# Mamba scan kernel: the second direction's last states, its sums and its tail rearranged over the engines

## The chip, the cores and the metric

One Trainium2 chip, all 8 cores, one launch. Each core works on 8 of 64 images, and each reads all the expert weights for itself. The metric is the time of the slowest core in device microseconds, the median of several runs. The cores don't exchange data inside the kernel.

## The reference

```
h = tokens(x)                      # 16x16 patches times a quantised weight, then quantised: 288 tokens x 192 per core
# attention part: a state space layer ("mamba") in both directions over the 36 tokens of an image
u, z = split(layernorm(h) @ in_w.T);  u = silu(conv(u));  dt, B, C = split(u @ xproj_w.T);  dt = softplus(dt @ dt_w.T + dt_b)
for each of 16 states n:           # per channel (384) and image
    hst = hst * exp(dt * A[n]) + (dt * u) * B[n]      # over the tokens, forward or backward
    y  += hst * C[n]
out = (y + u * D) * silu(z) @ out_w.T                 # both directions, then joined by proj_w
h = layernorm(h + x + combined @ proj_w.T + proj_b)
# expert part: 64 experts, 192 -> 768 -> 192, fed by softmax mixtures of an image's tokens
h = layernorm(h + experts(h))
```

All of it is float32 except the patch weights and the three-way bf16 split by which rows of B and C are spread over the partitions.

## The kernel before

Four stages follow each other, each a block with a barrier at its end (line 585 is the mixer's): `patch_stage`, `mixer_stage`, `route_stage`, `expert_stage`. The change lies in `mixer_stage` and in one count of `expert_stage`.

**Layout of the mixer.** Channels are 3 chunks of 128 partitions; T = 288 tokens are the columns. A tile of W = 864 columns holds three chunks. VectorE scans in *units* of 864 columns, 32 in all. Units 0 to 16 take one state n with its three channel chunks (units 0 to 15 are the first direction, unit 16 is state 0 of the second). The other 15 states of the second direction are grouped by threes: `three(u)` gives t (0 to 4) and the chunk c (0 to 2), and a unit takes three states of one chunk. Units 17 to 19 are t = 0, and units 29 to 31 are t = 4. I call c = 0, 1, 2 the first, second and third unit of a three.

**One unit.** ScalarE makes the decay exp(dt A) (line 932, three instructions). The input dt u B is made in PSUM, by VectorE as a product (`state_in`, line 1168), or, for each third unit of a three, by TensorE (`spread_in`, line 707): ScalarE makes diagonal matrices that hold B (`make_diag`, line 962), and TensorE multiplies the turned dt u by them. VectorE scans (line 1189) into one of a ring of `flow` tiles. GpSimd multiplies `flow` by the rows of C (`z`, line 1052 or 1056). TensorE adds the product into the y banks by an identity matrix: `add_y` (line 716), and in the threes `add_chunk` (line 741), where the three states' parts of 288 columns go to the same chunk of y, 6 matmul instructions in a first or third unit and 12 in a second, whose chunk straddles two banks (the trace has two instructions for each float32 `matmul` of the code, the order of instructions further down one). `spread_rows` (line 693) lays the next three's B rows into the B bank once the second unit was scanned. A scan also waits until the sum that frees its `flow` tile was made.

**Order on TensorE around the change.** In the loop over u: `spread_in` at second units, `spread_rows` at third ones, then `add_chunk(u - 1)`, then output products (residual at line 759, `out_product` at line 764) as the table `OUTPUT_UNITS` says, one or two a unit. These belong to the first direction and wait for nothing new. Then the tail: the products of the second direction's chunk 0 wait for `gate_chunk(0)` (line 1210), the sums of units 30 and 31 wait for GpSimd and VectorE, and each chunk is gated on VectorE before its four output products (72 rows x 192 columns each).

**VectorE's and GpSimd's tail.** Unit 31's product with C is cut in three: chunk part 0 on GpSimd (line 1100), parts 1 and 2 on VectorE (line 1231). Then come the gates and the statistics of the output rows (line 119). The barrier follows.

**ScalarE.** The SiLU of the second gate (`silu_kept`, line 860, with a table load ahead and one behind) stands after unit 21.

**SP.** It issues the weight loads of the 32 expert pairs, 2304 KB each, in an order written by hand. Eleven slots hold pairs 0 to 10. Pairs 0 to 7 are loaded before or during the mixer. Pair 8's slot lies over the mixer's dt, u and diagonal tiles: its first weights and FIRST_PART of its second come when both first gates are made, the rest when the last decay and the last `spread_in` are done. Pairs 9 and 10 are issued by the route stage after the barrier (line 155), and every later load waits for a slot that the experts freed.

## Time and profile before

| what | value |
| --- | --- |
| median of 3 runs | 362.51 us (361.92 to 364.3) |
| the profiled execution's own time | 362.48 us |
| its span, slowest core (core 4) | 360.6 us |
| spans of the other cores | 355.6 to 359.4 us |
| the mixer's barrier on core 4 | about 184.7 us |

Busy share of the span on core 4: TensorE 85%, VectorE 55%, ScalarE 36%, GpSimd 24%. HBM is read at 246 GB/s over the whole span. The span runs from the first to the last instruction of the core; the time outside it is 1.9 us. A row of the timeline merges neighbours of one kind: "3.80 ... x2" is two scans back to back.

### The profile page before, as it was taken

To read this page: it belongs to the slowest core of one execution; us is meant where nothing else is said; L and a number is where in the kernel's file an instruction comes from. 1 tells how busy PE (TensorE), PEld (TensorE's weight loads), DVE (VectorE), ACT (ScalarE), POOL (GpSimd) and SP (SyncE) were. 2 spreads that over 40 slices of the span, in tenths; PEclk is the share of its full clock that TensorE was granted. 3 is DMA by queue.
4 is the path that set the end of the run, shared out by engine and by line. 5 is a ranking of instruction groups with operands and counts; after the bars stand their busy time and mean duration, and the time that the engine had idled before them with its cause. 6 is when DMAs were issued, how large, how long until landed. Compare 5 with 4: busy or idle time off the path is not lost. (4 is left out here: it accounts for less than half of the span.)

```text
span 360.6 us, 6361 instructions; the slowest of 8 cores (355.6 to 360.6 us)
## 1 busy us (share of the span) xinstructions
PE 307.7 (85%) x2571; PEld 191.0 (53%) x2571; DVE 198.4 (55%) x315; ACT 128.8 (36%) x301; POOL 86.0 (24%) x70
## 2 busy tenths in 40 slices
PE   1799999957887988999989999999999949679992
PEld 1674578633433546878777254454444425546561
DVE  4999966899999999989755111221112111010113
ACT  1111154789999779897133200000100000000013
POOL 1000023025789986666511000000000000000000
PEclk9999999955999999999998799999999969999999
DMA  7999500999999272541239699999999999999970
GB/s 189 322 328 230 131 2 9 293 308 341 331 352 329 81 238 49 125 155 49 84 97 298 225 298 318 345 338 337 342 346 342 333 356 337 316 321 337 349 279 25
DMA packets 13077, 89.13 MB, mean 247 GB/s; under 512 B 1708, under 2 KB 2476, under 8 KB 4664
## 3 DMA queue, kind: packets, MB, share of 16 engines
q1 hardware_dynamic: 12892, 88.62, 76.8%
q8 instruction: 20, 0.33, 0.4%
q10 hardware_dynamic: 156, 0.11, 0.1%
q14 instruction: 9, 0.07, 0.1%
HBM read 88.49 MB, written 0.24 MB: 246 GB/s over the span
## 5 line engine op out<-in xcount | busy, mean ns | idle before, releaser
L1189 DVE TENSOR_TENSOR_SCAN flow<-decay,psum 128x864 f32<-128x864 f32 x32 | 62.2, 1951 | 2.1 <-PE psum L707 1.1
L1633 ACT ACTIVATE mix_flat<-psum 128x192 f32<-128x192 f32 x16 | 5.3, 330 | 138.4 <-PE psum L1573 138.4
L1677 DVE TENSOR_TENSOR mix_flat<-psum,owner 128x288 f32<-128x288 f32 x16 | 7.3, 457 | 75.4 <-PE psum L1581 75.4
L932 ACT ACTIVATE decay<-first_late,a_neg 128x280 f32<-128x280 f32 x96 | 43.5, 520 | 10.4 <-DVE flow L1189 6.9
L1052 POOL TENSOR_TENSOR flow<-flow,c_rows 128x864 f32<-128x864 f32 x17 | 34.3, 2019 | 14.3 <-DVE flow L1189 12.9
L716 PE MATMUL psum<-flow,ident 128*128 128x432 f32 x68 | 31.2, 584 | 4.3 <-POOL flow L1052 4.2
L1278 PE MATMUL psum<-early_slots,xs_flat 128*16 128x384 f32 x252 | 33.7, 520 | 0.2 <-DMA middle_slot<-in_experts 0.2
L1659 DVE COPY rows<-psum 128x384 f32<-128x384 f32 x16 | 8.9, 558 | 42.9 <-PE psum L1278 37.2
L1581 PE MATMUL psum<-mix_flat 128*72 128x192 f32 x128 | 24.3, 334 | 7.2 <-ACT mix_flat L1633 7.2
L1573 PE MATMUL psum<-early_slots,rows 128*32 128x192 f32 x504 | 25.8, 328 | 4.9 <-DMA early_slots<-in_experts 4.9
L741 PE MATMUL psum<-flow,ident 128*128 128x288 f32 (+1 forms) x120 | 25.5, 356 | 0.1
L150 PE MATMUL psum<-ident 128*128 128x128 f32 x198 | 24.5, 276 | 1.0 <-PEq L585 1.0
L1581 PEld LDWEIGHTS psum<-mix_flat 128*72 128x72 f32 x128 | 17.1, 143 | 15.0 <-ACT mix_flat L1633 13.2
L150 PEld LDWEIGHTS psum<-ident 128*128 128x128 f32 x198 | 22.1, 142 | 2.7 <-issue 2.4
L1573 PEld LDWEIGHTS psum<-early_slots,rows 128*32 128x32 f32 x504 | 17.7, 110 | 9.9 <-issue 6.9
L716 PEld LDWEIGHTS psum<-flow,ident 128*128 128x128 f32 x68 | 12.8, 206 | 15.5 <-issue 8.4
L741 PEld LDWEIGHTS psum<-flow,ident 128*128 128x128 f32 x120 | 18.4, 190 | 4.4 <-POOL flow L1056 1.4
L1278 PEld LDWEIGHTS psum<-early_slots,xs_flat 128*16 128x16 f32 x252 | 9.3, 100 | 18.5 <-issue 18.2
L421 PE MATMUL psum<-early_slots,tok_wT 128*128 128x504 bf16 (+1 forms) x90 | 18.4, 339 | 0.0
L1168 DVE TENSOR_TENSOR psum<-first_late,psum 128x864 f32<-128x864 f32 x16 | 17.0, 1061 | 1.2 <-PE psum L661 0.7
L1573 PE MATMUL psum<-late_slots,rows 128*32 128x192 f32 x192 | 12.5, 369 | 5.6 <-DMA late_slots<-in_experts 5.6
L280 ACT ACTIVATE f_size<-psum,tok_ab,wq_scale 128x252 f32<-128x252 f32 (+2 forms) x10 | 5.5, 599 | 30.8 <-PE psum L425 30.8
(243 smaller groups left out, 492.1 us busy)
## 6 DMA issues: line engine op xcount, KB each, us to landing
early_slots<-in_experts SPq DMA_DIRECT2D x42, 1152.0 KB, 29.5
late_slots<-in_experts SPq DMA_DIRECT2D x11, 1152.0 KB, 24.2
middle_slot<-in_experts SPq DMA_DIRECT2D x6, 1152.0 KB, 28.7
early_slots<-in_x_rest SPq DMA_DIRECT2D x3, 1512.0 KB, 19.1
w_slot<-in_experts SPq DMA_DIRECT2D x2, 1152.0 KB, 36.4
late_slots<-in_experts SPq DMA_DIRECT2D x2, 768.0 KB, 35.8
early_slots<-in_x_rest SPq DMA_DIRECT2D x2, 756.0 KB, 18.7
pack<-in_pack SPq DMA_DIRECT2D x1, 1201.5 KB
```

Of the source, the lines that this page charges most:

```text
L150: nc.tensor.transpose(bank(mem, k, 128), mem.ident, mem.ident)
L421: nc.tensor.matmul(wide, mem.tok_wT[:, kc, 0:WIDE], x[:, kc, :], start=kind == 0 and kc == 0, stop=kind == 2 and kc == KC - 1)
L716: last = nc.tensor.matmul(bank(mem, Y_BANK[d] + a, HALF), mem.ident, half(flow(u), a), start=u == 0, stop=n == NS - 1, skip_group_check=True)
L741: last = nc.tensor.matmul(bank(mem, Y_BANK[1] + a, high - low, 128, low - a * HALF), mem.ident, flow(u)[:, at + low:at + high], start=Fals ...
L932: last = nc.scalar.activation(images(chunk(mem.decay[u % DECAYS], k))[:, :, live], images(chunk(mem.dt[d], c))[:, :, live], ACT.Exp, scale ...
L1052: nc.gpsimd.tensor_tensor(chunks(flow(u)), chunks(flow(u)), mem.c_row[u % C_ROWS].unsqueeze(1).broadcast_to([128, CH, T]), ALU.mult).then_ ...
L1168: nc.vector.tensor_tensor(chunks(in_psum(u)), source, row, ALU.mult).then_inc(in_made, 1)
L1189: nc.vector.tensor_tensor_scan(tile[:, order], mem.decay[u % DECAYS][:, order], in_psum(u)[:, order], 0.0, ALU.mult, ALU.add).then_inc(sca ...
L1278: last = nc.tensor.matmul(bank(mem, UP_BANK + g % 2, HID // 2)[row:row + 2 * IMAGES], mem.xs[:, pair, k, :], mem.w1_slots[pair % W1_SLOTS] ...
L1573: last = nc.tensor.matmul(bank(mem, DOWN_BANK, D)[32 * e:32 * (e + 1)], mem.hidden[:, c * 32:(c + 1) * 32], mem.w2_slots[(2 * g + e // 2) ...
L1581: last = nc.tensor.matmul(sums(mem, i), mem.share[:, i * BLK:(i + 1) * BLK], mem.ys, start=False, stop=g == FOURS - 1, skip_group_check=True)
L1659: nc.vector.tensor_copy(mem.up_out, bank(mem, UP_BANK + g % 2, HALF_HID)).then_inc(copied, 1)
```

## The change

- **State inputs.** `SPREAD_THREES` is 4 where `THREES` is 5: for units 29, 30 and 31 VectorE makes all three inputs, so the fifth `spread_in` and the fifth set of diagonals go.
- **Sums.** Where `added_before(u)` holds (units 17, 19, 20, 22, 23, 25, 26, 28, 29 and 30), GpSimd adds part 0 of the product to part 1 right behind the product, and TensorE sums parts 1 and 2 alone.
- **Outputs.** At first units (20, 23, 26, 29) the output products stand ahead of `add_chunk`; one that was at unit 28 stands at unit 29.
- **Tail.** `gate_chunk(0)` stands ahead of the last scan, all four products of chunk 0 ahead of the sum of unit 30, and `gate_chunk(1)` between VectorE's two parts of the last product.
- **SiLU.** The second gate's SiLU stands after unit 28.
- **Ninth pair.** The second weights of pair 8 come in three parts: 288 KB with the first weights, 432 KB after the fourth `spread_in`, 432 KB after the last decay. The small diagonals move from `dtu1` into `first_late`, and the first set of them no longer waits for unit 16's input.

```diff
--- before.py
+++ after.py
@@ -52,7 +52,7 @@
 SLOTS = EARLY + MIDDLE + LATE
 W1_SLOTS = SLOTS + 1
 
-FIRST_PART = 3 * T
+FIRST_PART, SECOND_PART = 2 * T, 5 * T
 BLOCKS = ((0, 96), (96, 224), (224, T))
 HOLD_FIRST, HOLD_SECOND, HOLD_LAST = {4: 20, 3: 20}, {4: 20, 3: 20}, (20, 6, 4)
 LAST_CHUNKS = 2
@@ -482,8 +482,9 @@
 PE_LAZY = {3: (2,), 4: (3, 4), 5: (5,), 12: (6, 7), 13: (8,)}
 WHOLE_UNITS = NS + 1
 THREES = (2 * NS - WHOLE_UNITS) // CH
+SPREAD_THREES = THREES - 1
 SHORT_RING = 20
-OUTPUT_UNITS = tuple(range(NS + 2, 2 * NS - 2)) + (NS + 4, NS + 7, NS + 10, NS + 12)
+OUTPUT_UNITS = {18: 1, 19: 1, 20: 2, 21: 1, 22: 1, 23: 2, 24: 1, 25: 1, 26: 2, 27: 1, 28: 1, 29: 2}
 SKIP_UNITS = {8: ((0, 0),), 10: ((0, 1),), NS: ((1, 0), (1, 1))}
 
 
@@ -532,6 +533,10 @@
 
             return divmod(u - WHOLE_UNITS, CH)
 
+        def added_before(u):
+
+            return u < UNITS - 1 and (three(u)[1] != 1 or u == UNITS - 2)
+
         def states(t):
             return range(WHOLE_UNITS - NS + CH * t, WHOLE_UNITS - NS + CH * (t + 1))
 
@@ -579,7 +584,7 @@
 
         def in_psum(u=0):
 
-            at = B_BANK if u >= WHOLE_UNITS and three(u)[1] == 1 else IN_BANK
+            at = B_BANK if u >= WHOLE_UNITS and three(u)[0] < SPREAD_THREES and three(u)[1] == 1 else IN_BANK
             return mem.psum[:, at * BANK:at * BANK + W]
 
         with nc.Block() as block:
@@ -616,9 +621,10 @@
                     sp.wait_ge(z_made, WHOLE_UNITS + CH * (t - 1))
                     load_c(t)
 
+                sp.wait_ge(spread_in_made, SPREAD_THREES)
+                load_w2_part(sp, mem, w, EARLY + MIDDLE, slice(FIRST_PART, SECOND_PART), loaded)
                 sp.wait_ge(decayed, UNITS)
-                sp.wait_ge(spread_in_made, THREES)
-                load_w2_part(sp, mem, w, EARLY + MIDDLE, slice(FIRST_PART, W2_COLS), loaded)
+                load_w2_part(sp, mem, w, EARLY + MIDDLE, slice(SECOND_PART, W2_COLS), loaded)
 
             @block.tensor
             def _(pe):
@@ -728,7 +734,7 @@
                     else:
 
                         pe.wait_ge(gated, 2 + c)
-                    for k in range(CH):
+                    for k in range(1 if added_before(u) else 0, CH):
                         if u == UNITS - 1:
                             if k == 0:
                                 pe.wait_ge(third_z_made, 1)
@@ -789,7 +795,7 @@
                         spread_b(u + 1)
                     if u + 1 < WHOLE_UNITS:
                         spread_c(u + 1)
-                    if u >= WHOLE_UNITS and three(u)[1] == 1:
+                    if u >= WHOLE_UNITS and three(u)[1] == 1 and three(u)[0] < SPREAD_THREES:
                         spread_in(three(u)[0])
                     if u == WHOLE_UNITS - 1:
                         spread_rows(0)
@@ -804,22 +810,26 @@
                     if u == NS - 1:
 
                         turn_last_chunk()
+                    early = u > WHOLE_UNITS and three(u)[1] == 0
+                    if early:
+                        for _ in range(OUTPUT_UNITS[u]):
+                            first_output(outputs)
+                            outputs += 1
                     if u > WHOLE_UNITS:
                         add_chunk(u - 1)
                     elif u > 0:
                         add_y(u - 1)
                     for skipped in SKIP_UNITS.get(u, ()):
                         add_skip(*skipped)
-                    for _ in range(OUTPUT_UNITS.count(u)):
-                        first_output(outputs)
-                        outputs += 1
+                    if not early:
+                        for _ in range(OUTPUT_UNITS.get(u, 0)):
+                            first_output(outputs)
+                            outputs += 1
                 assert outputs == (1 + CH) * NBLK
 
-                for i in range(2):
+                for i in range(NBLK):
                     out_product(1, 0, i)
                 add_chunk(UNITS - 2)
-                for i in range(2, NBLK):
-                    out_product(1, 0, i)
                 add_chunk(UNITS - 1)
                 for c in range(1, CH):
                     for i in range(NBLK):
@@ -952,7 +962,6 @@
                     if t == 0:
                         act.wait_ge(turn_kept, 1)
                         act.wait_ge(turn_made, 2)
-                        act.wait_ge(in_made, WHOLE_UNITS)
                         act.wait_ge(c_saved, 16)
                     else:
                         act.wait_ge(spread_in_made, t)
@@ -1026,11 +1035,11 @@
                         keep_turned()
                     if u == WHOLE_UNITS:
                         make_diag(0, (0, 1, 2))
-                    if u > WHOLE_UNITS and three(u)[1] == CH - 1 and three(u)[0] + 1 < THREES:
+                    if u > WHOLE_UNITS and three(u)[1] == CH - 1 and three(u)[0] + 1 < SPREAD_THREES:
                         make_diag(three(u)[0] + 1, (0, 1))
-                    if u > WHOLE_UNITS and three(u)[1] == 0:
+                    if u > WHOLE_UNITS and three(u)[1] == 0 and three(u)[0] < SPREAD_THREES:
                         make_diag(three(u)[0], (2,))
-                    if u == NS + 5:
+                    if u == UNITS - 4:
                         silu_kept()
                         act.preload_act_table(ACT.Exp)
 
@@ -1053,7 +1062,11 @@
                                                 mem.c_row[u % C_ROWS].unsqueeze(1).broadcast_to([128, CH, T]), ALU.mult).then_inc(z_made, 1)
                     else:
                         wait_c(pool, three(u)[0])
-                        nc.gpsimd.tensor_tensor(flow(u), flow(u), c_rows(three(u)[0]), ALU.mult).then_inc(z_made, 1)
+                        step = nc.gpsimd.tensor_tensor(flow(u), flow(u), c_rows(three(u)[0]), ALU.mult)
+                        if added_before(u):
+                            chain.settle(pool, step)
+                            step = nc.gpsimd.tensor_tensor(chunk(flow(u), 1), chunk(flow(u), 0), chunk(flow(u), 1), ALU.add)
+                        step.then_inc(z_made, 1)
 
                 def lower_parts(d):
 
@@ -1169,7 +1182,7 @@
 
                 def spread_by_pe(u):
 
-                    return u >= WHOLE_UNITS and three(u)[1] == CH - 1
+                    return u >= WHOLE_UNITS and three(u)[1] == CH - 1 and three(u)[0] < SPREAD_THREES
 
                 def scan(u):
                     if spread_by_pe(u):
@@ -1218,18 +1231,20 @@
                 for u in range(UNITS):
                     if not spread_by_pe(u):
                         state_in(u)
+                    if u == UNITS - 1:
+                        gate_chunk(0)
                     scan(u)
 
                     if u in (NS + 2, NS + 3):
                         gate(u - NS - 2)
 
-                gate_chunk(0)
                 ve.wait_ge(scanned, UNITS)
                 wait_c(ve, THREES - 1)
                 for k in range(1, CH):
                     tile = chunk(flow(UNITS - 1), k)
                     nc.vector.tensor_tensor(tile, tile, chunk(c_rows(THREES - 1), k), ALU.mult).then_inc(last_z_made, 1)
-                gate_chunk(1)
+                    if k == 1:
+                        gate_chunk(1)
                 gate_chunk(2)
                 row_stats(nc, mem, ve, out_psum, out_made, 1)
 
@@ -1547,7 +1562,7 @@
 
                 def w2_loads(pair):
 
-                    return pair // SLOTS + (2 if pair % SLOTS == EARLY + MIDDLE else 1)
+                    return pair // SLOTS + (3 if pair % SLOTS == EARLY + MIDDLE else 1)
 
                 def down(g):
                     pe.wait_ge(hidden_ready, g + 1)
@@ -1727,7 +1742,9 @@
             buffers[x] = first_late[:, k * W:(k + 1) * W]
         buffers["xd1"], buffers["dt1"] = first_late[0:XD, 4 * W:4 * W + T], first_late[:, 4 * W + T:]
         assert 5 * W + T == PAIR_COLS and 4 * W >= W1_COLS + FIRST_PART
-        buffers["diag_rest"] = first_late[:, W1_COLS + FIRST_PART:4 * W + T]
+        assert W1_COLS + SECOND_PART == 4 * W + T
+        buffers["diag_first"] = first_late[:, W1_COLS + FIRST_PART:W1_COLS + FIRST_PART + CH * 96]
+        buffers["diag_rest"] = first_late[:, W1_COLS + FIRST_PART + CH * 96:4 * W + T]
         packout = sum(PACKOUT.values())
         buffers["packout"] = first_late[0:DH, 0:packout]
         buffers["tok_raw"] = first_late[:, packout:packout + 2 * PIXELS].rearrange("p (a k) -> p a k", a=2)
@@ -1737,7 +1754,6 @@
         buffers |= parts(buffers["pack128"], PACK128)
 
         buffers["xproj_wT"] = buffers["dtu1"][:, 0:2 * CH * XD]
-        buffers["diag_first"] = buffers["dtu1"][:, 2 * T:]
         buffers["b_turned"] = buffers["a_log"][:, 0:len(BLOCKS) * NS]
         with ExitStack() as before:
             allocate(nc, before, buffers, {
```

On TensorE, one three in the middle of the second direction (the sums of units 20, 21 and 22, the output products and the spreading of the next B rows), before:

```order
L741 MATMUL psum<-flow,ident 128x288 x3
L764 MATMUL psum<-mix_wT,gate 72x192
L693 MATMUL psum<-split,pick 128x288
L693 MATMUL psum<-split,pick 128x224
L693 MATMUL psum<-split,pick 128x64
L693 MATMUL psum<-split,pick 128x288
L741 MATMUL psum<-flow,ident 128x144 x6
L764 MATMUL psum<-mix_wT,gate 72x192
L741 MATMUL psum<-flow,ident 128x288 x3
L764 MATMUL psum<-mix_wT,gate 72x192 x2
```

And after:

```order
L747 MATMUL psum<-flow,ident 128x288 x2
L770 MATMUL psum<-mix_wT,gate 72x192
L699 MATMUL psum<-split,pick 128x288
L699 MATMUL psum<-split,pick 128x224
L699 MATMUL psum<-split,pick 128x64
L699 MATMUL psum<-split,pick 128x288
L747 MATMUL psum<-flow,ident 128x144 x6
L770 MATMUL psum<-mix_wT,gate 72x192 x3
L747 MATMUL psum<-flow,ident 128x288 x2
```

The sums of units 20 and 22 have two instructions' columns instead of three (288, x2 for x3), that of unit 21 is as it was (144, x6), and the two output products that stood behind unit 22's sum stand ahead of it.

On TensorE, the tail from the sum of unit 29 on, before (ahead of these rows stand the fifth `spread_in`, six rows of line 707, and ahead of them one output product and unit 28's sum):

```order
L741 MATMUL psum<-flow,ident 128x288 x3
L764 MATMUL psum<-mix_wT,gate 72x192 x2
L741 MATMUL psum<-flow,ident 128x144 x6
L764 MATMUL psum<-mix_wT,gate 72x192 x2
L741 MATMUL psum<-flow,ident 128x288 x3
L764 MATMUL psum<-mix_wT,gate 72x192 x8
```

And after (no `spread_in` stands ahead; the first row is unit 27's sum):

```order
L747 MATMUL psum<-flow,ident 128x144 x6
L770 MATMUL psum<-mix_wT,gate 72x192 x3
L747 MATMUL psum<-flow,ident 128x288 x4
L770 MATMUL psum<-mix_wT,gate 72x192 x4
L747 MATMUL psum<-flow,ident 128x144 x4
L747 MATMUL psum<-flow,ident 128x288 x3
L770 MATMUL psum<-mix_wT,gate 72x192 x8
```

The outputs of units 28 and 29 stand together (x3), then the sums of units 28 and 29 (288, x4), all four products of chunk 0, unit 30's sum (144, x4 for x6), unit 31's sum and the last eight products.

On VectorE, the last three units and the tail, before:

```order
L1168 TENSOR_TENSOR psum<-dtu,psum 128x864
L1189 SCALAR_TENSOR_TENSOR flow<-decay,psum 128x864
L1168 TENSOR_TENSOR psum<-dtu,psum 128x864
L1189 SCALAR_TENSOR_TENSOR flow<-decay,psum 128x864 x2
L1210 TENSOR_TENSOR gate<-psum,gate 128x288
L1231 TENSOR_TENSOR flow<-flow 128x288 x2
L1210 TENSOR_TENSOR gate<-psum,gate 128x288 x2
L119 BN_STATS stats<-psum 72x6 x4
```

And after:

```order
L1181 TENSOR_TENSOR psum<-dtu,psum 128x864
L1202 SCALAR_TENSOR_TENSOR flow<-decay,psum 128x864
L1181 TENSOR_TENSOR psum<-dtu,psum 128x864
L1202 SCALAR_TENSOR_TENSOR flow<-decay,psum 128x864
L1181 TENSOR_TENSOR psum<-dtu,psum 128x864
L1223 TENSOR_TENSOR gate<-psum,gate 128x288
L1202 SCALAR_TENSOR_TENSOR flow<-decay,psum 128x864
L1245 TENSOR_TENSOR flow<-flow 128x288
L1223 TENSOR_TENSOR gate<-psum,gate 128x288
L1245 TENSOR_TENSOR flow<-flow 128x288
L1223 TENSOR_TENSOR gate<-psum,gate 128x288
L119 BN_STATS stats<-psum 72x6 x4
```

There is an input product ahead of every scan (line 1181), the first gate stands ahead of the last scan (1202), and the second between the two products with C (1245).

## Rows read from the trace of the kernel before

**Rows 1.** The cores: span and mean granted TensorE clock

```profile
core 4: 360.6 us, clock 0.957
core 6: 359.4 us, clock 0.958
```

**Rows 2.** The chain that ended last: start, us, what

```profile
267.96 41.52 DMA early_slots<-in_experts
...
320.98 31.13 DMA late_slots<-in_experts
```

**Rows 3.** Busy time by stretch, core 4: then granted clock, DMA share, GB/s

```profile
120.00:130.00 10.00, 8.67 (x34) 4.67 (x33) 9.69 (x8) 6.50 (x16) 9.74 (x9) 1.00 0.62 185
176.00:185.00 9.00, 7.47 (x45) 6.20 (x46) 4.27 (x14) 0.00 (x0) 1.34 (x4) 1.00 0.21 72
200.00:205.00 5.00, 4.51 (x33) 1.20 (x27) 0.56 (x1) 0.00 (x0) 0.00 (x0) 0.70 0.44 159
310.00:352.00 42.00, 37.54 (x451) 25.41 (x448) 5.07 (x19) 2.33 (x8) 0.00 (x0) 1.00 0.95 318
```

**Rows 4.** Waits from 138 to 186 us: total, times, longest

```profile
DVE psum L1168 <- PE psum L693: 1.2, 3, 0.5
DVE flow L1189 <- PE psum L707: 1.1, 2, 0.8
```

**Rows 5.** Timeline of VectorE: start, us, instruction, [idle before it]

```profile
150.48 1.06 DVE L1168 TENSOR_TENSOR psum<-dtu,psum 128x864 f32<-128x864 f32 x1 [0.38 <-PE psum L693]
...
157.39 1.95 DVE L1189 TENSOR_TENSOR_SCAN flow<-decay,psum 128x864 f32<-128x864 f32 x1 [0.78 <-PE psum L707]
...
172.36 3.80 DVE L1189 TENSOR_TENSOR_SCAN flow<-decay,psum 128x864 f32<-128x864 f32 x2
176.07 0.43 DVE L1210 TENSOR_TENSOR gate<-psum,gate 128x288 f32<-128x288 f32 x1
176.42 1.42 DVE L1231 TENSOR_TENSOR flow<-flow 128x288 f32<-128x288 f32 x2
178.94 0.46 DVE L1210 TENSOR_TENSOR gate<-psum,gate 128x288 f32<-128x288 f32 x1 [1.10 <-PE psum L741]
...
183.16 1.28 DVE L119 BATCH_NORM_STATS2 stats<-psum 72x6 f32<-72x192 f32 x4 [1.49 <-PE psum L764]
```

**Rows 6.** Timeline of TensorE

```profile
152.39 1.72 PE L741 MATMUL psum<-flow,ident 128*128 128x288 f32 x6
153.95 0.81 PE L764 MATMUL psum<-mix_wT,gate 128*72 128x192 f32 x4
155.25 0.79 PE L707 MATMUL psum<-dtu,dtu_turned 96*128 96x192 f32 x4 [0.48 <-ACT first_late L962]
155.87 1.49 PE L707 MATMUL psum<-first_late,dtu_turned 128*128 128x256 f32 x8
...
177.27 1.63 PE L741 MATMUL psum<-flow,ident 128*128 128x144 f32 x12
...
181.01 2.76 PE L764 MATMUL psum<-mix_wT,gate 128*72 128x192 f32 x16
```

**Rows 7.** Timeline of GpSimd

```profile
73.10 0.41 POOL L1061 CAST split<-first_late 32x288 bf16<-32x288 f32 x1 [11.58 <-DVE first_late L1130]
73.58 0.42 POOL L1062 CAST split<-first_late 32x288 bf16<-32x288 f32 x1
...
148.33 4.00 POOL L1056 TENSOR_TENSOR flow<-flow,c_rows 128x864 f32<-128x864 f32 x2 [1.06 <-DVE flow L1189]
...
176.36 0.80 POOL L1100 TENSOR_TENSOR flow<-flow 128x288 f32<-128x288 f32 x1
```

**Rows 8.** GpSimd, costliest forms: busy us, mean ns

```profile
L254 POOL TENSOR_TENSOR phi_sq<-pack 96x128 f32<-96x128 f32 x1 | 3.0, 2991 | 42.0 <-DMA b<-in_b 42.0
```

**Rows 9.** Timeline of ScalarE

```profile
146.65 1.28 ACT L860 ACT_TABLE_LOAD   x1
...
150.18 1.37 ACT L932 ACTIVATE decay<-first_late,a_neg 128x280 f32<-128x280 f32 x3
```

**Rows 10.** Timeline of SP: the first load behind the barrier

```profile
184.70 0.33 SPq L155 DMA_DIRECT2D late_slots<-in_experts  x1
```

**Rows 11.** The first up products on TensorE, core 4

```profile
198.27 5.10 PE L1278 MATMUL psum<-early_slots,xs_flat 128*16 128x384 f32 x24
```

**Rows 12.** The same on core 6

```profile
197.42 2.78 PE L1278 MATMUL psum<-early_slots,xs_flat 128*16 128x384 f32 x24
```

## The prediction

> **What bounds the kernel now.** I read the cores first [rows 1]: core 4 is the slowest at 360.6 us, and its profiled execution took 362.48 us, 1.9 us more than the span. The median of the runs is 362.51, so a sum made on this execution stands for the median as it is.
>
> Then the chain that ended last [rows 2]: from 268 us to 352 us it is mostly weight transfers, and the windows show why: from 310 to 352 us the DMA engines are 95% busy at 318 GB/s [rows 3]. The experts are bound by the stream of weights. What starts this stream is the mixer's barrier: pairs 9 and 10 are issued at 184.70 us [rows 10], right behind it, and the slots of the first pairs come free only when the first expert products run, at 198 us. No load of the stream can start sooner by anything else. So each microsecond by which the barrier comes earlier moves the route stage, the stream and the end alike, and the change is worth what it moves the barrier at 184.70.
>
> Before the barrier VectorE sets the pace. From unit 17 on it works back to back except for short waits [rows 4]: 1.2 us in three waits for `spread_rows` (line 693) and 1.1 us in two for `spread_in` (line 707). The long one of these is 0.78 us at unit 25 [rows 5], and TensorE was itself waiting for ScalarE's diagonals just before [rows 6], because the SiLU with its two table loads stood there: 3.5 us from 146.65 to 150.18 [rows 9]. After the last scan (172.36 + 3.80 = 176.16 us) a tail of 8.28 us follows to the end of the statistics (183.16 + 1.28 = 184.44) in which VectorE mostly waits for TensorE, 1.10, some 1.8 and 1.49 us [rows 5].
>
> **The change part by part.** *Sums with an addition on GpSimd.* A sum of a first or third unit takes 1.72 us for six instructions [rows 6], so with four it takes 1.72 x 4/6 = 1.15. GpSimd pays a part addition of 288 columns, which I take as 0.80 (line 1100, same size and kinds) plus 0.07 for waiting for its own product, the gap between 73.10 + 0.41 and 73.58 [rows 7]. Its two products take 4.00 us [rows 7], so a three costs it 6.0 + 2 x 0.87 = 7.8 us, under VectorE's 8.0 (two input products of 1.09 with their gap and three scans of 1.95). What the form costs in place is not shown, so both ends: 0.42 us (the cast of 288 columns, [rows 7]) and 2.99 us (the costliest addition-like product, 96x128, [rows 8]). I take 0.80, since that row is the same operation on the same tiles.
>
> *What is late next.* The third unit's scan needs `spread_in`, and this now stands behind the sum of the three before, which waits for GpSimd. For unit 25: products of units 21 and 22 from 148.33 to 152.33, addition to 153.20, sum to 154.35, `spread_in` 2.11 (155.25 to 157.36, [rows 6]) to 156.46. VectorE comes there at 150.48 - 0.33 + 1.09 + 1.99 + 1.09 + 1.95 = 156.3 (the pitch of input product and scan in front of it). So 0.2 us of wait stay where 0.78 stood. The `spread_rows` waits shrink from 0.4 to some 0.05, as TensorE comes there 0.3 to 0.6 us sooner. The outputs ahead of the sums fill the time in which TensorE waits for GpSimd, two of them 0.81 us [rows 6]; this is why the sum is not late for its own sake. The wait of 0.34 us at unit 19 stays: it is the first `spread_in`, which still waits for the diagonals and these for the skip's sum. Of the removable 2.0 us (1.2 + 0.78) I count 1.6 as gone.
>
> *SiLU after unit 28.* 3.5 us on ScalarE beside two scans with inputs; the last decay then ends some 6.4 us after scan 27, and scan 31 starts 9.5 us after it. Covered. The SiLU is done about 4 us before the first gate.
>
> *Unit 31's input on VectorE.* +1.1 us (1.06 and the gap, [rows 5]), on the path. It takes the fifth `spread_in` off TensorE and its diagonals off ScalarE, which no longer held anyone there.
>
> *Tail.* `gate_chunk(0)` ahead of the last scan: +0.43 us [rows 5]. It waits for unit 29's sum: scan 29's end + 2.02 + 0.87 + 1.15 + hand-overs = 4.1 us, and VectorE comes there after 1.09 + 1.99 + 1.09 = 4.2. Tied, 0.1 us allowed. So the last scan ends at 176.16 - 1.6 + 1.1 + 0.43 + 0.1 = 176.2 us, as before. Behind its end E: first product with C 0.71 (1.42 for two), second gate to E + 1.2; sum of unit 31, parts 0 and 1 to E + 2.4, part 2 (made by E + 1.95) to E + 3.0; third gate to E + 3.45 beside the products of chunk 1, which end at E + 4.35 (2.76 for eight products, rows 6, so 1.38 for four); chunk 2's to E + 5.75; statistics 0.67 later, as before (181.01 + 2.76 = 183.77 against 184.44). That is 6.4 against 8.28 us. The sum of unit 30 (1.63 before for 12 instructions, [rows 6]) runs under the last scan's end and no longer stands between gates: GpSimd hands it over at about E - 0.8.
>
> *Ninth pair in three parts.* No byte more, one more issue on SP (0.33 us each, [rows 10]), and all three are issued by 171 us when the queue has little else: nothing. The diagonals in another place: nothing.
>
> *Sum.* -1.6 + 1.1 + 0.43 + 0.1 on the scans and 6.4 - 8.28 = -1.88 behind them: -1.85, of which I take 1.8: barrier at 182.9, the profiled execution at 360.7 us.
>
> **Two rules of the skill.** GpSimd does the product of 864 columns in 2.02 us [rows 7] where VectorE's row of that size has 1.06 [rows 5]. The Trainium skill (GPSIMD Engine Reference, 4.1 Engine selection) says that additions on a tile belong on VectorE, GpSimd being about twice as slow with two inputs. The trace agrees on the ratio. By that rule the ten additions would stand on VectorE, at 0.43 us each for 288 columns [rows 5]: 4.3 us on the path, 365.0 in place of 360.7. VectorE bounds this stretch and GpSimd doesn't, so here the slower engine is the cheaper one.
>
> TensorE holds 1.00 of its clock from 120 to 130 us, where it is busy 8.67 of 10 us, and from 176 to 185, with gaps [rows 3]. The Trainium skill (TensorE: Matmul & The Clock Gate, What's actually happening) says that the clock is gated by how busy the engine has been recently. By that rule a lighter TensorE speaks against this change; what it would cost is the fourth rival below, from rows.
>
> **The rivals.**
> 1. *Nothing comes through.* The stalls removed on VectorE come back as waits for GpSimd's longer work, and the earlier tail is eaten by the first load's landing. For: GpSimd goes from 6.0 to 7.8 us of 8.0 in a three. Against: what its rows add up to above. If half of the 1.88 us stays away and 0.5 us more of waits remain: -0.4, 362.1 us.
> 2. *Slower: GpSimd becomes the bound.* If product, settling and addition cost more than 0.87 by d, the chain through units 19, 22 and 25 to the third scans and the one through unit 29 to the first gate each lengthen by d, 4d in all. The gain is gone from d = 0.45, so an addition of 1.25 us decides it. At the upper end of 2.99 us, d = 2.2 and the time is 360.7 + 8.8 = 369.5 us; at 1.5 us it is 363.5. Against: the row of 0.80.
> 3. *The first up products.* On core 4 they take 5.10 us [rows 11], at a clock between the two levels (0.70 in 200 to 205 us, [rows 3]), on core 6 2.78 at full clock [rows 12], and on core 4 the freed slots come late: 159 GB/s there [rows 3]. If the moved stage runs at 2.4 GHz on core 4, it gains up to 2.3 us more, but core 6, which had none of it, is the slowest then at 359.4 + 1.9 - 1.8 = 359.5 us. If core 6 falls to half clock instead, 361.9.
> 4. *The mixer's tail at 1.2 GHz.* TensorE's 5.7 us of sums and products behind E would take 5.10/2.78 = 1.83 times as long [rows 11, 12]: +4.7, 365.4 us. Against: full clock in 120 to 130 and 176 to 185.
>
> **How the numbers follow.** Forecast 0.62; nothing comes through 0.13; GpSimd bound 0.07; first up products 0.15, both ways; tail at half clock 0.03. About 1%, 3.6 us, is what a measurement of this kernel can tell from no change. The forecast is half of that. Faster by over 1% needs the third rival and 0.6 us more than my sum: 0.10. Slower by over 1% needs an addition over 2 us or the fourth rival: 0.06. The other 0.84 lie within. The range goes from 358.9 (third rival with every removable wait gone) to 362.9 (rival 1 with a core at the half clock, or the second with an addition near 1.35 us).
>
> **What would show it.** Right: the product with C and the addition behind it on GpSimd 2.02 and 0.80 us; unit 25's wait near 0.2 us and those for line 699 under 0.1; the last scan ending within 0.5 us of 176.2; statistics ending 6.4 us behind it; SP's first load behind the barrier at 182.9; the last expert stretch as long as before. Wrong: an addition over 1.2 us, the last scan later than 177, a tail over 7.5 us, or an end that doesn't move with the barrier.

## The result and the profile after

The changed kernel takes 361.44 us (median of 16 runs, 360.18 to 362.97) against 362.51: the ratio is 0.9957 with a 95% interval from 0.9938 to 0.9976, so 1.56 us less (362.51 x 0.0043; 0.9 to 2.2). The two medians themselves differ by 1.07 us, which lies within that interval. Either is inside 1%. The profiled execution took 362.37 us, one of the slower ones, on core 0 with a span of 360.5 us.

In the profiled execution the barrier hardly moved: on its slowest core, core 0, the statistics end at 184.32 us and SP's first load behind the barrier stands at 184.58, where core 4 had 184.44 and 184.70 before (182.9 was forecast for the load). The spans of the two are 360.5 and 360.6 us.

```profile
184.58 0.33 SPq L155 DMA_DIRECT2D late_slots<-in_experts  x1
```

The total hides two things of opposite sign. I use one measure from here on, the *mixer time*: from the start of unit 16's input product to the end of the output statistics, which doesn't depend on when the core began. Before, it is 129.64 to 184.44 us on core 4, 54.80 us, and 54.77 to 54.84 on all eight cores. The prediction's sum means 52.95. After, it is different on each core:

```
core          0      1      2      3      4      5      6      7
before    54.80  54.83  54.80  54.79  54.80  54.84  54.77  54.80
after     54.00  54.13  54.35  54.30  54.35  55.63  54.02  55.68
```

The mean is 54.56, so in this execution only 0.24 us came through of 1.85, and two cores are slower than before. The timeline of VectorE on core 0 after (start, us, instruction, [idle before it and who ended it]) shows where:

```profile
146.91 3.80 DVE L1202 TENSOR_TENSOR_SCAN flow<-decay,psum 128x864 f32<-128x864 f32 x2
150.84 1.06 DVE L1181 TENSOR_TENSOR psum<-dtu,psum 128x864 f32<-128x864 f32 x1
...
155.02 3.92 DVE L1202 TENSOR_TENSOR_SCAN flow<-decay,psum 128x864 f32<-128x864 f32 x2
...
173.26 1.06 DVE L1181 TENSOR_TENSOR psum<-dtu,psum 128x864 f32<-128x864 f32 x1
175.20 0.46 DVE L1223 TENSOR_TENSOR gate<-psum,gate 128x288 f32<-128x288 f32 x1 [0.88 <-PE psum L747]
175.57 1.94 DVE L1202 TENSOR_TENSOR_SCAN flow<-decay,psum 128x864 f32<-128x864 f32 x1
177.55 0.46 DVE L1245 TENSOR_TENSOR flow<-flow 128x288 f32<-128x288 f32 x1
178.82 0.46 DVE L1223 TENSOR_TENSOR gate<-psum,gate 128x288 f32<-128x288 f32 x1 [0.81 <-PE psum L747]
```

Up to the input of unit 31 the forecast holds: where unit 25 waited 0.78 us [rows 5], units 24 and 25 now stand back to back (3.92 us for two scans against 3.80 without any wait: 0.12 us), and the input of unit 23 follows 0.13 us behind scan 22 where 0.38 stood. Then the first gate waits 0.88 us for TensorE and the second 0.81. TensorE on the same core:

```profile
170.12 1.24 PE L747 MATMUL psum<-flow,ident 128*128 128x288 f32 x4
173.17 1.99 PE L747 MATMUL psum<-flow,ident 128*128 128x288 f32 x4 [1.81 <-POOL flow L1068]
175.71 2.10 PE L770 MATMUL psum<-mix_wT,gate 128*72 128x192 f32 x8 [0.55 <-DVE gate L1223]
177.64 1.14 PE L747 MATMUL psum<-flow,ident 128*128 128x144 f32 x8
```

The sums of units 28 and 29 are of one size, and on this core the first takes 1.24 us and the second 1.99. Between them the engine stood idle for 1.81 us, waiting for GpSimd's addition of unit 29; before the change the fifth `spread_in` ran there. The windows of core 0 give the reason for the 1.99 (PE busy first, then at the end of the row granted clock, DMA share, GB/s):

```profile
168.00:172.00 4.00, 3.22 (x19) 2.24 (x17) 3.90 (x4) 3.95 (x6) 3.77 (x3) 1.00 0.00 0
172.00:174.00 2.00, 0.83 (x3) 0.63 (x4) 1.97 (x2) 0.79 (x1) 1.73 (x3) 0.88 0.69 181
174.00:176.00 2.00, 1.45 (x4) 0.62 (x3) 1.12 (x3) 0.00 (x0) 1.92 (x2) 0.50 0.10 40
176.00:178.00 2.00, 2.00 (x11) 1.69 (x11) 1.97 (x2) 0.00 (x0) 0.59 (x2) 0.77 0.00 0
178.00:180.00 2.00, 1.45 (x10) 1.13 (x9) 0.83 (x3) 0.00 (x0) 0.67 (x1) 1.00 0.03 8
```

The clock falls to 0.50, its lower level of 1.2 GHz, behind the idle stretch, at about 173.5 us, and is back at about 176.9. It does so on all eight cores, somewhat sooner or later, where before all eight hold 1.00 from 166 to 190 us. On six cores it stays low for some 3.4 us; on cores 5 and 7 for some 6.8 us, and these two have the longest mixer times. Core 5:

```profile
172.05 2.29 PE L747 MATMUL psum<-flow,ident 128*128 128x288 f32 x4 [1.81 <-POOL flow L1068]
174.88 2.83 PE L770 MATMUL psum<-mix_wT,gate 128*72 128x192 f32 x8 [0.55 <-DVE gate L1223]
```

On cores 1 to 4 the fall comes later. There the sum of unit 29 still has its 1.24 us and the first gate waits for nobody; what is slowed are chunk 0's products (2.63 to 2.83 us, against 1.52 at the full clock in the run `held` below) and the sum of unit 30, and the second gate waits 1.67 to 1.92 us. Core 1:

```profile
171.99 1.24 PE L747 MATMUL psum<-flow,ident 128*128 128x288 f32 x4 [1.81 <-POOL flow L1068]
173.78 2.83 PE L770 MATMUL psum<-mix_wT,gate 128*72 128x192 f32 x8 [0.55 <-DVE gate L1223]
176.41 1.31 PE L747 MATMUL psum<-flow,ident 128*128 128x144 f32 x8
```

GpSimd is as the prediction priced it, 0.79 us for the addition and 0.08 for the settling (138.63 - 136.54 - 2.01):

```profile
136.54 2.01 POOL L1065 TENSOR_TENSOR flow<-flow,first_late 128x864 f32<-128x864 f32 x1 [1.06 <-DVE flow L1202]
138.63 0.79 POOL L1068 TENSOR_TENSOR flow<-flow 128x288 f32<-128x288 f32 x1
...
177.60 1.07 POOL L1113 TENSOR_TENSOR flow<-flow 128x288 f32<-128x288 f32 x1 [1.41 <-DVE flow L1202]
```

### The profile page after: what moved, and what is told of

The parts are those of the page before. It is cut to its first block and busy times, and to the rows that moved or that the text cites. A ratio compares the mean times of both kernels' runs of the same rounds, so it can differ in the third digit from the quotient of the medians.

```text
span 360.5 us, 6294 instructions; the slowest of 8 cores (355.0 to 360.5 us)
## 1 busy us (share of the span) xinstructions
PE 301.3 (84%) x2537; PEld 185.0 (51%) x2537; DVE 199.3 (55%) x316; ACT 126.6 (35%) x292; POOL 94.8 (26%) x80
## 5 line engine op out<-in xcount | busy, mean ns | idle before, releaser
L722 PE MATMUL psum<-flow,ident 128*128 128x432 f32 x68 | 29.9, 564 | 4.3 <-POOL flow L1061 4.2
L1588 PE MATMUL psum<-early_slots,rows 128*32 128x192 f32 x504 | 27.5, 345 | 4.2 <-DMA early_slots<-in_experts 4.2
L747 PE MATMUL psum<-flow,ident 128*128 128x144 f32 (+1 forms) x98 | 21.6, 360 | 4.7 <-POOL flow L1068 2.9
L1588 PEld LDWEIGHTS psum<-early_slots,rows 128*32 128x32 f32 x504 | 18.7, 115 | 9.8 <-issue 6.2
L722 PEld LDWEIGHTS psum<-flow,ident 128*128 128x128 f32 x68 | 12.3, 197 | 15.1 <-issue 8.0
L747 PEld LDWEIGHTS psum<-flow,ident 128*128 128x128 f32 x98 | 14.6, 192 | 9.3 <-POOL flow L1068 5.5
```

The source lines that it names most:

```text
L722: last = nc.tensor.matmul(bank(mem, Y_BANK[d] + a, HALF), mem.ident, half(flow(u), a), start=u == 0, stop=n == NS - 1, skip_group_check=True)
L747: last = nc.tensor.matmul(bank(mem, Y_BANK[1] + a, high - low, 128, low - a * HALF), mem.ident, flow(u)[:, at + low:at + high], start=Fals ...
L1588: last = nc.tensor.matmul(bank(mem, DOWN_BANK, D)[32 * e:32 * (e + 1)], mem.hidden[:, c * 32:(c + 1) * 32], mem.w2_slots[(2 * g + e // 2) ...
```

## The experiments

Twelve kernels, each compared with the kernel before on the same chip. The table has the ratio of time and the mixer time of the profiled execution, with the number of cores that show it.

```
label             ratio    95% interval        mixer time, us (cores)
held              0.9920   0.9888 to 0.9952    52.72 (8)
no_adds           0.9949   0.9925 to 0.9973    53.51 (8)
spread5           0.9945   0.9916 to 0.9974    52.72 (8)
tail_old_held     1.0002   0.9973 to 1.0031    53.80 (4), 55.31 (4)
adds_only         1.0010   0.9989 to 1.0030    54.61 (7), 56.13 (1)
silu_only         0.9994   0.9968 to 1.0020    54.05 (8)
spread4_only      1.0069   1.0039 to 1.0099    56.03 (1), 57.5 (6), 59.26 (1)
tail_only         1.0020   1.0001 to 1.0040    55.21 (6), 56.93 (2)
useful_fill       0.9924   0.9898 to 0.9949    52.72 (6), 53.87 (2)
outs_late_held    0.9963   0.9941 to 0.9984    54.30 (8)
silu_old_held     0.9933   0.9911 to 0.9956    53.72 (7), 54.90 (1)
two_parts_held    0.9918   0.9896 to 0.9941    52.72 (8)
```

**held.** The changed kernel with a filler:

```diff
+                def hold(count):
+                    for _ in range(count):
+                        nc.tensor.matmul(bank(mem, 0, 128, 128, 2 * D), mem.ident, mem.ident, start=False, stop=False, skip_group_check=True)
...
+                    if u == UNITS - 2:
+                        hold(7)
                     if u > WHOLE_UNITS:
                         add_chunk(u - 1)
```

> Theory C (clock): in the changed kernel TensorE stands idle 1.8 us ahead of the sum of unit 29, where the fifth spread_in stood, and its clock then falls to 1.2 GHz for 3.4 to 5 us on all eight cores. Seven 128-column float32 products into unused columns of bank 0 (about 1.75 us, nothing reads them) fill this hole. C expects a granted clock of 1.00 on all cores through the tail, the sum of unit 29 at 1.24 us on all, and the mixer from unit 16's input to the end of the statistics at 53.0 us on every core (54.0 to 55.7 in the changed kernel), so some 1.3 us less in time: 360.1. Rival O (order): the tail is long by its hand-overs, whatever the clock; then the filler changes nothing or adds up to 0.2 us: 361.4.

The clock is 1.00 on all cores from 166 to 190 us, and the mixer time is 52.72 us on every one, 0.2 under the prediction's sum. The ratio of 0.992 is 2.9 us less than before; its interval overlaps that of the changed kernel (0.9938 to 0.9976), so what the clock costs is shown by the mixer times, and by the times only in its direction. TensorE and VectorE of core 0 with the filler:

```profile
170.56 1.24 PE L747 MATMUL psum<-flow,ident 128*128 128x288 f32 x4
171.64 1.72 PE L778 MATMUL psum<-ident 128*128 128x128 f32 x14
173.62 1.24 PE L747 MATMUL psum<-flow,ident 128*128 128x288 f32 x4 [0.26 <-POOL flow L1075]
```

```profile
174.90 0.46 DVE L1230 TENSOR_TENSOR gate<-psum,gate 128x288 f32<-128x288 f32 x1
175.27 1.94 DVE L1209 TENSOR_TENSOR_SCAN flow<-decay,psum 128x864 f32<-128x864 f32 x1
177.25 0.46 DVE L1252 TENSOR_TENSOR flow<-flow 128x288 f32<-128x288 f32 x1
177.99 0.46 DVE L1230 TENSOR_TENSOR gate<-psum,gate 128x288 f32<-128x288 f32 x1 [0.28 <-PE psum L747]
```

Work that nobody reads, put into an idle stretch, takes 1.3 to 3.0 us off the mixer. On core 0, at the full clock, the sum of unit 29 has 1.24 us for 1.99, the first gate waits for nobody, and the second 0.28 us for 0.81. Theory C holds and theory O falls.

**no_adds.**

```diff
-            return u < UNITS - 1 and (three(u)[1] != 1 or u == UNITS - 2)
+            return False
```

> The changed kernel with the additions left to TensorE again (all three parts summed there, GpSimd makes the products only). Theory C: the sum of unit 28 is longer (1.72) and the product of unit 29 is handed over 0.87 us sooner, so the hole ahead of unit 29's sum is 0.7 us instead of 1.8 and the clock stays at 1.00; mixer 53.3 to 53.6 us from unit 16's input, time about 360.3. Rival A (the additions pay): TensorE is late again at the third units and the next B rows, waits of 0.4 us each come back, 1.2 us in all, and the mixer takes 54.6 or more, time 361.5 or more.

The wait ahead of unit 29's sum is 0.85 us, the clock stays at 1.00 on all cores, and the mixer time is 53.51 us, as C said. Of rival A's waits one is there, 0.47 us for the B rows. So the ten additions are worth 0.79 us at the full clock (53.51 - 52.72), and in the changed kernel as it is they cost more than they bring, since they lengthen the idle stretch: 54.56 (the mean) with them, 53.51 without. The times (0.9957 and 0.9949) can't tell the two apart.

**spread5.**

```diff
-SPREAD_THREES = THREES - 1
+SPREAD_THREES = THREES
-                    if u == UNITS - 4:
+                    if u == UNITS - 3:
                         silu_kept()
```

> The changed kernel with the fifth spread_in back on TensorE (its diagonals on ScalarE, the SiLU behind them after unit 29). Theory C: TensorE has no hole over 0.8 us, the clock stays at 1.00 in the tail; VectorE saves the input of 1.1 us, but the sum of unit 29 now stands behind the spread_in and the first gate waits for it about 1 us; mixer 53.3 to 53.9 us. Theory O: tail as in the changed kernel, 54.5 us or more.

Better than expected, 52.72 us on all cores with the clock at 1.00: TensorE has 2.00 us of `spread_in` where the filler stood. The 1.1 us of the input product which VectorE saves is waited off ahead of the first gate, which waits 1.22 us for unit 29's sum, and the last scan ends 46.45 us behind unit 16's start, as in `held`. So that part of the change has no value of its own in this order, and it opens the hole.

**tail_old_held.** The tail in the order of before, with the filler:

```diff
-                for i in range(NBLK):
+                for i in range(2):
                     out_product(1, 0, i)
                 add_chunk(UNITS - 2)
+                for i in range(2, NBLK):
+                    out_product(1, 0, i)
...
-                    if u == UNITS - 1:
-                        gate_chunk(0)
...
+                gate_chunk(0)
...
-                    if k == 1:
-                        gate_chunk(1)
+                gate_chunk(1)
```

> The changed kernel with the tail in the old order (first gate behind the last scan, two products, the sum of unit 30, two products; the second gate behind both products with C), and the hole filled as in the run before. Both theories: it prices the reordering at full clock. By the sum of the prediction the reordered tail saves 1.4 us behind the last scan and costs 0.4 ahead of it: 53.9 us against 53.0 with the new order, time 361.0.

On four cores 53.80, where 53.9 was expected; on the other four 55.31 at a clock down to 0.50. The gate behind the last scan makes a new idle stretch of 2.30 us on all eight cores. Behind it the clock fell on those four alone; on core 1 the sum of unit 30 takes 2.12 us for the 1.14 of the cores that kept it:

```profile
175.52 1.16 PE L770 MATMUL psum<-mix_wT,gate 128*72 128x192 f32 x4 [2.30 <-DVE gate L1232]
176.48 2.12 PE L747 MATMUL psum<-flow,ident 128*128 128x144 f32 x8
```

So the reordering is worth 1.1 us at full clock and up to 2.6 with what it does to the clock.

**adds_only, silu_only, spread4_only, tail_only.** Each has one part of the change in the kernel before. In spread4_only the small diagonals still lie where unit 31's input product reads dt u, so that one unit is computed from other numbers.

> The kernel before with one part of the change: the additions on GpSimd (ten of 0.79 us), the rest as it was, the fifth spread_in too. Theory C: spread_in stands ahead of unit 29's sum, so TensorE has no hole, the clock stays at 1.00 and the mixer (unit 16's input to the end of the statistics, 54.80 us before) comes down by the waits for the B rows (three of some 0.35) and the shorter sum of unit 30 (0.5): 53.4 to 53.9 us. Rival P: the additions on GpSimd themselves bring the idle time that lets the clock fall; then it falls here too, and the mixer takes 54.5 us or more.

> The kernel before with the second gate's SiLU and its two table loads moved alone (behind the last diagonals, after unit 29). It should give back the wait of 0.78 us at unit 25 and a part of the wait of 0.47 us behind it, 0.9 us: mixer 53.9 us, clock 1.00. If TensorE was the true bound there, under 0.4 us.

> The kernel before with the last three inputs all made by VectorE, nothing else. It costs an input product of 1.1 us on VectorE and takes 2.1 us off TensorE, which leaves a hole of about 0.7 to 0.9 us ahead of unit 29's sum. Theory C: a hole of that size was harmless in no_adds, so clock 1.00; mixer 54.80 + 1.1 = 55.9 us, time slower by 1 us. If the missing spread_in alone lets the clock fall, mixer 57 or more.

> The kernel before with the tail in the new order alone (first gate ahead of the last scan, four products ahead of unit 30's sum, second gate between the products with C). The fifth spread_in stands ahead of unit 29's sum, so the first gate waits some 1.5 us and the last scan ends 1.9 us later; the tail behind it falls from 8.3 to 6.4 us: mixer 54.8 to 55.0 us, no gain alone, clock 1.00. If the parts were independent it would gain 1.4 us: 53.4.

No part shows a gain in time by itself, though the interval of silu_only leaves room for the 0.75 us that its mixer gained. *adds_only*: 54.61 us, my expectation missed by 0.7 to 1.2. The waits for B rows do go, but with the outputs behind the sum, the sum waits for GpSimd and `spread_in` comes late: 0.26, 0.76, 0.63 and 0.30 us at units 22, 25, 28 and 31. On one core the clock fell all the same, at 177 us, behind a wait of 1.2 us ahead of the first gate's outputs; so P isn't excluded in full: additions lengthen the idle stretches. *silu_only*: 54.05, so -0.75 where -0.9 was expected, about the wait of 0.78 us alone. *spread4_only*: the one core with the clock at 1.00 has 56.03 (+1.2, as expected); six have 57.4 to 57.7 with a clock down to 0.50, and one, where it also fell at 139.6 us, has 59.26. The idle stretches of 1.10 and 2.71 us are the same on all eight. Core 0:

```profile
173.83 1.72 PE L742 MATMUL psum<-flow,ident 128*128 128x288 f32 x6 [1.10 <-POOL flow L1057]
178.26 0.87 PE L765 MATMUL psum<-mix_wT,gate 128*72 128x192 f32 x4 [2.71 <-DVE gate L1211]
178.97 2.45 PE L742 MATMUL psum<-flow,ident 128*128 128x144 f32 x12
```

C's number for it missed, as I had looked at the hole ahead of unit 29's sum alone and not at the one behind it. *tail_only*: 55.21, the forecast loss, since the first gate waits for a sum that stands behind `spread_in`. On two cores it is 56.93, and this is another place: the clock is low from 139 to 142 us, behind the wait of 1.01 us for the first diagonals, which is in the kernel before too.

```profile
136.72 0.79 PE L707 MATMUL psum<-dtu,dtu_turned 96*128 96x192 f32 x4 [1.01 <-ACT first_late L960]
137.35 1.48 PE L707 MATMUL psum<-first_late,dtu_turned 128*128 128x256 f32 x8
138.76 3.08 PE L741 MATMUL psum<-flow,ident 128*128 128x288 f32 x6
```

**useful_fill.** The changed kernel, with three output products moved into the hole in place of a filler:

```diff
-OUTPUT_UNITS = {18: 1, 19: 1, 20: 2, 21: 1, 22: 1, 23: 2, 24: 1, 25: 1, 26: 2, 27: 1, 28: 1, 29: 2}
+OUTPUT_UNITS = {18: 1, 19: 1, 20: 2, 21: 1, 22: 0, 23: 2, 24: 1, 25: 0, 26: 2, 27: 1, 28: 0, 29: 2, 30: 3}
-                    early = u > WHOLE_UNITS and three(u)[1] == 0
+                    early = u > WHOLE_UNITS and three(u)[1] == 0 or u == UNITS - 2
```

> The changed kernel with useful work in the hole: the output products of units 22, 25 and 28 (one each) stand ahead of unit 29's sum, 1.14 us for three. Theory C: the hole shrinks from 1.8 to about 0.7 us, the clock stays at 1.00 on all cores, mixer 52.7 us from unit 16's input as with the filler, no work added; time 0.992 of before. If only a hole closed in full keeps the clock, some cores still show 54 us or more.

The wait ahead of unit 29's sum is 0.85 us and the clock stays at 1.00 from 166 to 190 us on all cores; 52.72 us on six of them, 53.91 and 53.83 on two where the scans were late already (on core 4 the clock is 0.50 from 139 to 142 us, the place that tail_only showed, and behind it VectorE waits 1.08 us for B rows, on the other core 1.01). Its time is 0.9924 of before (2.7 us less). With held and two_parts_held it is the best version, and the only one of them that adds no work.

That place shows in four of the traces, on six cores in all: one in spread4_only, two in tail_only, two here, and one in silu_old_held (its core with 54.90). The wait of about 1 us for the first diagonals that precedes it is on every core of every trace.

**outs_late_held, silu_old_held, two_parts_held.** The changed kernel with the filler and one part undone each.

```diff
-                    early = u > WHOLE_UNITS and three(u)[1] == 0
+                    early = False
```

```diff
-                    if u == UNITS - 4:
+                    if u == NS + 5:
```

```diff
-                load_w2_part(sp, mem, w, EARLY + MIDDLE, slice(FIRST_PART, SECOND_PART), loaded)
```

(and the third part from FIRST_PART on, with the count of the pair's second loads back at 2)

> The changed kernel with the filler, and the output products of first units behind the sums again, as before. The sum waits for GpSimd with nothing to do and the products then stand between it and the next spread_in: by adds_only, waits of 0.26, 0.3 and 0.6 us for spread_in at units 22, 25 and 28 come back, 1.1 us: mixer 53.8 us against 52.72. If the order of the products doesn't matter: 52.7.

> The changed kernel with the filler, and the SiLU where it was, after unit 21. ScalarE's diagonals for unit 25 come 3.5 us later: wait of 0.75 us at unit 25, and the three behind it starts as late: mixer 53.4 us against 52.72. silu_only gave 0.75 in the kernel before.

> The changed kernel with the filler, and the second weights of the ninth pair in two parts: 288 KB early, 864 KB after the last decay. Every theory: they land before the barrier or just behind it, and are needed 40 us later; mixer 52.7, time as with the filler alone (0.992 of before).

The outputs ahead of the sums are worth 1.58 us (54.30 against 52.72), half as much again as expected, with waits for `spread_in` of 0.26, 0.63 and 0.63 us at units 22, 25 and 28. The SiLU is worth 1.00 us, where 0.7 was expected: unit 25 waits 1.03 us. One thing in outs_late_held limits theory C: TensorE idles 1.35 us ahead of three sums and 1.02 ahead of a fourth on all eight cores, and the clock holds 1.00 there. The third part of the ninth pair is worth nothing.

## Why the prediction was right or wrong

- **What bounds the kernel**: that a microsecond of the barrier is one of the time fits the runs in the main: the versions with 52.72 us on all cores have ratios of 0.992, 0.9945 and 0.9918, the ones at 54.3 and above have 0.996 to 1.007; silu_only (54.05 us, 0.9994) stands out of the order. The intervals are about 1 us wide on either side, so it is shown in its direction, not to the tenth. The mixer isn't all that sets the time: from the end of the statistics to the end of the span the cores of the kernel before take 171.8 to 176.2 us.
- **Additions on GpSimd**: 0.80 + 0.07 predicted, 0.79 + 0.08 measured.
- **Waits of VectorE**: 1.6 us of 2.0 were to go. Where 2.0 stood in four waits, the changed kernel has some 0.1 us each at units 23 and 25 and next to nothing at 26 and 29; another 0.1 has come at unit 28, and the 0.34 us at unit 19 stay, as predicted. The last scan ended 46.52 us behind unit 16's start before, and the forecast was that it stays there: at the full clock it is 46.45 (held, and cores 1 to 4 of the changed kernel), on the other four cores 47.16 to 47.49.
- **Outputs ahead of the sums**: I gave them no term and only said that the sum is not late by them. They carry 1.58 us, the largest of the parts that were undone one by one; without them the additions bring next to nothing (adds_only).
- **SiLU**: no loss, as predicted, and 1.0 us gained where I counted it in the waits.
- **Unit 31's input** (+1.1) and **the first gate ahead of the last scan** (+0.43 + 0.1): 1.06 us and 0.46, both right as durations. The 0.1 us allowed for the gate's wait is none at the full clock and 0.82 to 1.17 us on cores 0, 5, 6 and 7 of the changed kernel. That 1.1 us buys nothing I didn't see; spread5 shows it.
- **Tail**: 6.4 us predicted for 8.28. At the full clock it is 6.25 to 6.28 (held). In the changed kernel it is 6.81 to 8.22. This is the step that failed, and in it the term "second gate to E + 1.2" (E is the end of the last scan): with the filler it is E + 1.2, in the changed kernel E + 1.8 to E + 3.2. The term, like the 1.15 for unit 29's sum ahead of it, takes TensorE's sums and chunk 0's products at 2.4 GHz, and on every core some of them ran at 1.2. The eight products at the end kept their 2.76 us on all cores, so the 1.38 for four was right.
- **The product with C**: 0.71 us was half of a row of two. The two are 1.05 and 0.45 us before; after, they are 0.46 and 0.45, and GpSimd's is 1.07 for 0.80. The slip cost nothing in the sum, since the second gate waits for TensorE.
- **The clock**: it was my fourth rival, with 0.03, priced at +4.7 for the tail as a whole. I dismissed it by two stretches of [rows 3] in which the engine had no single long pause, and never worked out what stood on TensorE between the sums of units 28 and 29 once `spread_in` was gone. Those two rows were right and were the wrong ones to look at. It came on all eight cores and cost the mixer 1.3 to 3.0 us (54.00 to 55.68 against 52.72), less than the price, as it was back after 3.4 us on six cores and 6.8 on two.
- **The first up products** (third rival): before, four of eight cores have them at 3.94 to 5.10 us instead of 2.78, after, two of eight (4.45 both). Core 4 is rid of them, as this rival had it; core 0 has them before and after, and is the slowest core after. In each of the fourteen traces the cores with slow first up products take longer from the end of the statistics to the end of the span than the others, by 1.2 to 3.2 us in the mean, and in twelve the slowest core is one of them. That they cause it wasn't isolated.

The total is near the forecast, 1.56 us (1.07 by the medians) for 1.8, though the mixer of the profiled execution gained 0.24 only and its barrier moved by 0.1 us where 1.8 was forecast. That execution is slower than the median by 0.9 us. How much of the rest is a milder fall of the clock in other executions, and how much comes from the first up products, stays open, since there is one trace of it. So the nearness of the total is, as far as the traces show, luck. What is shown is that the sum was right, to 0.2 us, for a clock that the change itself took away.

## What to carry to other kernels

When a change takes work off TensorE, work out its idle stretches as well as its sums, above all ahead of a chain in which other engines wait for it: the loss can come back as a lower clock on the instructions that follow. Independent products moved into such a stretch shorten it and add no work: 0.85 us for 1.81 here, and the clock stayed. A part of a rearrangement that is worth nothing alone, as the tail's order was, can be worth a microsecond inside the whole, so price each one by undoing it, too.

## What the runs showed of the hardware

In the changed kernel VectorE's product with C starts at 177.55 us and takes 0.46 us, and GpSimd's starts at 177.60 and takes 1.07. Before, GpSimd's started at 176.36 and took 0.80 [rows 7], and VectorE's, 0.06 us behind it, took 1.05 of the 1.42 of the two [rows 5]:

```profile
176.42 1.05 DVE L1231 TENSOR_TENSOR flow<-flow 128x288 f32<-128x288 f32 x1
```

With no such neighbour it takes 0.45 us on VectorE (at 179.20 us after, GpSimd idle), and an addition of this size on GpSimd takes 0.79 beside VectorE's scans. So two engines that each read two tiles at once slow each other, and here the one that started 0.05 to 0.06 us later paid, on all eight cores of both traces. In adds_only, where GpSimd starts 0.4 us behind VectorE's first product, both are longer, 0.75 and 1.01 us, so this is no rule for other offsets. The Trainium skill (GPSIMD Engine Reference, 8. Key points) says that GpSimd shares its SBUF interfaces with VectorE and that they contend when VectorE's instruction has two SBUF inputs; by that rule the trace agrees, and the input product with one input in PSUM is 1.05 to 1.06 us beside a busy GpSimd everywhere.

The clock's falls are not the same on all cores of one execution: in useful_fill two cores of eight, in tail_only two, in tail_old_held four, behind the same instructions and the same waits. One profile of one core would have shown either. Nor does the length of an idle stretch alone decide:

```
idle stretch of TensorE       where                      clock fell behind it on
0.98 to 1.02 us, unit 19      all fourteen traces        6 cores of 112
1.35, 1.02, 1.36, 1.35 us     outs_late_held             0 of 8
1.35, 1.02, 1.36, 1.03, 1.23  adds_only                  1 of 8, behind the last
1.81 us                       the changed kernel         8 of 8
2.30 us                       tail_old_held              4 of 8
2.71 us, 1.10 before it       spread4_only               7 of 8
```

What else decides is not shown by these runs.
